# Spreading the experts' weights over the partitions with TensorE instead of through DRAM

## What was changed

The trip through DRAM is gone. VectorE splits the f32 weight into three bf16 parts whose sum is the weight (`WPART`), and eight TensorE products (one per 128 tokens) turn the 24 columns of 3 parts x 8 experts into 24 rows; ScalarE copies them as bf16 (`WROW3`, now 24 x 1,024). For each expert, `spread_weight(e)` multiplies a 24 x 128 matrix of zeros and ones (`ROWS`, which picks the three rows of expert e) by these rows, once per half, in bf16: the f32 weight then stands on all partitions in a bank of `rb`. `weighted(e)` reads it from there, in four operations instead of three. `HG3` has three slots instead of four, and `weighted(e)` and `down(e)` are done one expert earlier where the order allows it.

```diff
--- before.py
+++ after.py
@@ -271,12 +271,11 @@
         HU = ARENA[:, 3072:6144].rearrange("p (h t) -> p h t", h=3)
         WINF = ARENA[:, 6144:6144 + 3 * HID2].rearrange("p (k h) -> p k h", k=3)
 
-        HG3 = ARENA[:, 0:4 * 1536].rearrange("p (s t) -> p s t", s=4)
-        HW3 = ARENA[:, 6144:6144 + 3 * 1536].rearrange("p (s t) -> p s t", s=3)
-        WROW3 = ARENA[:, 10752:10752 + NE * TOK].rearrange("p (e t) -> p e t", e=NE)
-        OUTT = ARENA[:, 18944:19968]
-        WT3 = ARENA[:, 19968:20032]
-        WT3T = ARENA[0:NE * NT, 20032:20160]
+        HG3 = ARENA[:, 0:3 * 1536].rearrange("p (s t) -> p s t", s=3)
+        HW3 = ARENA[:, 4608:4608 + 3 * 1536].rearrange("p (s t) -> p s t", s=3)
+        WROW3 = ARENA[:, 9216:9728].bitcast(BF16)
+        WPART = ARENA[:, 9728:9728 + NT * 3 * NE].rearrange("p (t e) -> p t e", t=NT)
+        OUTT = ARENA[:, 10240:11264]
 
         def SP_OF(p, e):
 
@@ -389,8 +388,7 @@
         s_int = sem("s_int")
         s_win = sem("s_win")
         s_fw = sem("s_fw")
-        s_wcol, s_wdram = sem("s_wcol"), sem("s_wdram")
-        s_wrow = [sem(f"s_wrow{e}") for e in range(NE)]
+        s_wp = sem("s_wp")
         s_hw = sem("s_hw")
         s_pj = sem("s_pj")
         s_acc = sem("s_acc")
@@ -403,8 +401,6 @@
 
 
         scratch = [nc.dram_tensor(f"scratch{i}", (H16 * 6 * DH, TOK), BF16, kind="Internal").ap() for i in range(6)]
-
-        wrows = nc.dram_tensor("wrows", (NE * NT, P), F32, kind="Internal").ap()
 
         block = stack.enter_context(nc.Block())
 
@@ -546,12 +542,6 @@
 
             sp.wait_ge(s_fa, PV_AT[2] + UNITS // 4)
             sp.dma_start(CX, ctx_in).then_inc(s_ldcx, 16)
-            sp.wait_ge(s_wcol, 1)
-            sp.dma_start(wrows, WT3T).then_inc(s_wdram, 16)
-            sp.wait_ge(s_wdram, 16)
-            by_expert = wrows.rearrange("(e t) j -> e (t j)", e=NE)
-            for e in range(NE):
-                sp.dma_start(WROW3[:, e, :], by_expert[e:e + 1, :].to_broadcast([P, TOK])).then_inc(s_wrow[e], 16)
             for c in range(NC):
 
                 sp.wait_ge(s_x, c + 1)
@@ -1113,8 +1103,10 @@
             for k in range(3 * NE):
                 if k == 3 * 3:
 
-                    act.wait_ge(s_fb, ROWS_AT + 1)
-                    nc.scalar.activation(WT3T, bank[(4, 5)[ROWS_AT % 2]][0:NE * NT, 0:P], ACT.Copy).then_inc(s_wcol, 1)
+                    for c in range(NC):
+                        act.wait_ge(s_fb, ROWS_AT + c + 1)
+                        nc.scalar.activation(WROW3[0:3 * NE, half(c)], bank[(4, 5)[(ROWS_AT + c) % 2]][0:3 * NE, :],
+                                             ACT.Copy).then_inc(s_eb, 1)
                 src = ra.take(act)
                 if k >= 4:
 
@@ -1729,13 +1721,27 @@
 
             def weight_rows():
 
+                pe.wait_ge(s_wp, 1)
+                for c in range(NC):
+                    bk = rb.fill(pe)
+                    for i in range(4):
+                        mm = nc.tensor.matmul(bk[0:3 * NE, i * P:(i + 1) * P], WPART[:, 4 * c + i, :], ident,
+                                              start=True, stop=True)
+                    mm.then_inc(s_fb, 1)
                 pe.wait_ge(s_eb, rb.n)
-                bk = rb.fill(pe)
-                nc.tensor.matmul(bk[0:NE * NT, 0:P], WT3, ident, start=True, stop=True).then_inc(s_fb, 1)
+
+            weighted_at = {}
+
+            def spread_weight(e):
+
+                weighted_at[e] = rb.n + NC
+                for c in range(NC):
+                    product(rb, [(ROWS[0:3 * NE, e * P:(e + 1) * P], WROW3[0:3 * NE, half(c)])], s_fb)
 
             def down(e):
 
-                pe.wait_ge(s_hw, 3 * (e + 1))
+                pe.wait_ge(s_hw, NC * (e + 1))
+                pe.wait_ge(s_eb, weighted_at[e])
                 for c in range(NC):
                     nc.tensor.matmul(bank[2 + c][:, :], w("wpj", 2 * e * D, (2 * e + 1) * D),
                                      HW3[:, e % 3, half(c)], start=(e == 0), stop=False)
@@ -1757,8 +1763,12 @@
                     places()
                 if e == 2:
                     weight_rows()
-                for k in DOWN_AT[e]:
-                    down(k)
+                spreads, downs = SPREAD_AT[e], DOWN_AT[e]
+                for i in range(max(len(spreads), len(downs))):
+                    if i < len(spreads):
+                        spread_weight(spreads[i])
+                    if i < len(downs):
+                        down(downs[i])
             down(NE - 1)
             pe.wait_ge(s_ed, rd.n)
             for c in range(NC):
@@ -2345,32 +2355,44 @@
                 link(nc.vector.tensor_tensor(WT8, WT8, RDEN3.to_broadcast([P, NT, NE]), ALU.mult))
 
                 places = rb.take(dve)[:, 0:NT * NE].rearrange("p (t e) -> p t e", t=NT)
-                nc.vector.scalar_tensor_tensor(WT3.rearrange("p (e t) -> p t e", e=NE), places, float(CAP), WT8, ALU.is_lt,
-                                               ALU.mult).then_inc(s_eb, 1)
+                nc.vector.scalar_tensor_tensor(WT8, places, float(CAP), WT8, ALU.is_lt, ALU.mult).then_inc(s_eb, 1)
+                dve.wait_ge(s_eb, rb.n)
+                for i in range(3):
+                    link(nc.vector.tensor_copy(WBF, WT8))
+                    part = nc.vector.tensor_copy(WPART[:, :, NE * i:NE * (i + 1)], WBF)
+                    if i < 2:
+                        link(part)
+                        link(nc.vector.tensor_tensor(WT8, WT8, WPART[:, :, NE * i:NE * (i + 1)], ALU.subtract))
+                part.then_inc(s_wp, 1)
+                rb.n += NC
+
+            done_at = {}
 
             def gated(e):
 
-                if e >= 4:
-                    dve.wait_ge(s_hw, 3 * (e - 3))
+                if e >= 3:
+                    dve.wait_ge(s_hw, NC * (e - 2))
+                    dve.wait_ge(s_eb, done_at[e - 3])
                 for i in range(3):
                     k = 3 * e + i
                     src = rd.take(dve)
                     dve.wait_ge(s_ea, SILU_AT[1] + k + 1)
-                    nc.vector.tensor_tensor(HG3[:, e % 4, i * 512:(i + 1) * 512], src[:, :], RING[:, k % 4, :],
+                    nc.vector.tensor_tensor(HG3[:, e % 3, i * 512:(i + 1) * 512], src[:, :], RING[:, k % 4, :],
                                             ALU.mult).then_inc(s_ed, 1)
 
             def weighted(e):
 
                 if e >= 3:
                     dve.wait_ge(s_pj, e - 2)
-                dve.wait_ge(s_wrow[e], 16)
-                dve.wait_ge(s_ed, HU_AT + 3 * e + 3)
-                nc.vector.tensor_tensor(HW3[:, e % 3, 0:TOK], HG3[:, e % 4, 0:TOK], WROW3[:, e, :],
-                                        ALU.mult).then_inc(s_hw, 1)
                 for c in range(NC):
+                    wgt = rb.take(dve)
                     r = slice(F2 * c, F2 * c + F2)
-                    nc.vector.tensor_tensor(HW3[r, e % 3, TOK:TOK + 512], HG3[r, e % 4, TOK:TOK + 512],
-                                            WROW3[r, e, half(c)], ALU.mult).then_inc(s_hw, 1)
+                    dve.wait_ge(s_ed, HU_AT + 3 * e + 3)
+                    nc.vector.tensor_tensor(HW3[:, e % 3, half(c)], HG3[:, e % 3, half(c)], wgt[:, :],
+                                            ALU.mult).then_inc(s_hw, 1)
+                    nc.vector.tensor_tensor(HW3[r, e % 3, TOK:TOK + 512], HG3[r, e % 3, TOK:TOK + 512],
+                                            wgt[r, :], ALU.mult).then_inc(s_eb, 1)
+                done_at[e] = rb.n
 
             for e in range(NE):
                 gated(e)
@@ -2378,7 +2400,7 @@
                     top2(2)
                 if e == 1:
                     weights()
-                for k in WEIGHTED_AT[e]:
+                for k in SPREAD_AT[e]:
                     weighted(k)
             dve.wait_ge(s_acc, 2)
             nc.vector.tensor_copy(OUTT[:, half(1)], bank[3][:, :]).then_inc(s_ot[1], 1)
@@ -2414,8 +2436,8 @@
 HU_AT = 3 * NC
 ROWS_AT = RB_AT[3] + 2
 
-WEIGHTED_AT = [[], [], [], [0], [1, 2], [3, 4], [5, 6], [7]]
-DOWN_AT = [[], [], [], [], [0], [1, 2], [3, 4], [5, 6]]
+SPREAD_AT = [[], [], [0], [1], [2], [3, 4], [5, 6], [7]]
+DOWN_AT = [[], [], [], [0], [1], [2], [3, 4], [5, 6]]
 
 
 # ---- launch: one core; numpy only lays the data out ----
```

## What the kernel has to compute

```python
scores = softmax(xf @ w_gate)                       # N=1024 tokens, 8 experts
weights, idx = top_k(scores, 2)
pos = (cumsum(one_hot(idx)) * one_hot(idx)).sum(-1) - 1
valid = pos < 512                                    # capacity of an expert
h = einsum('ecd,edf->ecf', exp_x, c_fc)              # 128 -> 384
a, g = split(h, 2); h = silu(a) * g                  # 192 hidden values
exp_out = einsum('ecf,efd->ecd', h, c_proj)          # 192 -> 128
out = (gathered * weights * valid).sum(over the two) 
x = x + tanh(g_ffn[3]) * out
```

## Where the time went without the edit

| | |
|---|---|
| time, median of 3 runs | 746.65 us (746.07 to 747.3) |
| the profiled execution | 746.65 us, its span 744.9 us |
| granted clock of TensorE, mean | 0.967 |
| busy: TensorE (PE) | 688.9 us, 92% |
| busy: VectorE (DVE) | 560.3 us, 75% |
| busy: ScalarE (ACT) | 489.3 us, 66% |
| `gated`, each of 3 per expert (L2359) | 690 ns |
| `weighted`, one of 1,024 columns (L2368), two of 64 x 512 (L2372) | 1,222 ns and 682 ns |
| first instruction of the product that turns the weights (L1734) | starts at 687.88 us |
| loads of `WROW3` from `wrows` | 8, 512.0 KB each, 7.5 us from issue to landing |

### Its profile

How to read it: one execution, slowest core, us unless ns; L and a number is a source line. 1 busy time by engine, 2 the same in 40 slices (tenths; PEclk the granted TensorE clock), 3 DMA queues, 4 the chain that set the end, 5 groups by cost and what they waited for, 6 DMA issues and landing times.

```text
span 744.9 us, 14725 instructions
## 1 busy us (share of the span) xinstructions
PE 688.9 (92%) x4872; PEld 368.8 (50%) x4872; DVE 560.3 (75%) x1749; ACT 489.3 (66%) x1342; POOL 215.0 (29%) x197
## 2 busy tenths in 40 slices
PE   6999999799999998999699999999979999989997
PEld 3655566466566432333245566655335665563332
DVE  4789898779998578677956999976038888845663
ACT  3778894389996688588857999834666666523201
POOL 2614662371444277336713032331000000000000
PEclk9899999899999989999899999999999999999999
DMA  5786000175000000000001600000000000000500
GB/s 204 158 253 259 1 3 1 33 162 127 3 2 2 2 0 1 0 2 0 0 22 45 128 2 2 2 29 1 0 0 1 1 2 1 0 1 1 227 2 28
DMA packets 20987, 31.81 MB, mean 43 GB/s; under 512 B 1648, under 2 KB 17968, under 8 KB 20272
## 3 DMA queue, kind: packets, MB, share of 16 engines
q1 hardware_dynamic: 20912, 30.86, 14.5%
HBM read 23.22 MB, written 7.63 MB: 41 GB/s over the span
## 4 chain that ended last, share of the span: by engine, by line
PE 69%; DVE 16%; ACT 8%; issue 5%; DMA 1%; POOL 1%; DVEq 0%; ACTq 0%; SPq 0%
PE bank L1137 12%; PE bank L1378 9%; DVE RING L1940 5%; PE bank L1408 4%; PE bank L1251 4%; PE bank L1540 4%; PE bank L1238 4%; DVE RING L1952 4%; PE bank L1327 4%; PE bank L1265 3%; PE bank L1527 3%; PE bank L1388 2%; PE bank L1740 2%; PE bank L1713 2%; PE bank L1158 2%
## 5 line engine op out<-in xcount | busy, mean ns | idle before, releaser
L938 ACT ACTIVATE RING<-RING,NMX 128x256 f32<-128x256 f32 x384 | 190.9, 500 | 25.8 <-DVE NMX L1940 24.1
L1940 DVE CUSTOM_DVE_ANT_0 RING<-bank,ADJM 128x256 f32<-128x256 f32 x384 | 145.5, 418 | 19.6 <-PE bank L1327 16.6
L1378 PE MATMUL bank<-W,RING 128*128 128x128 f32 x768 | 118.5, 287 | 5.4 <-ACT RING L950 5.1
L1378 PEld LDWEIGHTS bank<-W,RING 128*128 128x128 f32 x768 | 83.6, 144 | 52.9 <-ACT RING L938 41.5
L1952 DVE COPY RING<-bank 128x512 f32<-128x512 f32 x144 | 98.6, 686 | 5.6 <-PE bank L1378 5.2
L618 POOL TENSOR_TENSOR SUMS<-SUMS,small 128x8 f32<-128x8 f32 x36 | 59.2, 1644 | 127.0 <-ACT RING L938 127.0
L576 POOL TENSOR_TENSOR small<-small 128x2 f32<-128x2 f32 (+2 forms) x17 | 19.4, 1138 | 215.0 <-DVE small L1798 214.9
L938 ACT ACTIVATION_READ_ACCUMULATOR RING<-RING,NMX 128x1 f32 x384 | 72.8, 189 | 0.0
L852 ACT ACTIVATE RING<-bank,NMX 128x512 f32<-128x512 f32 x64 | 43.4, 684 | 39.1 <-DVE NMX L1882 29.2
L1882 DVE TENSOR_REDUCE NMX<-bank 128x1 f32<-128x512 f32 x64 | 39.8, 683 | 31.4 <-PE bank L1238 31.3
L1540 PE MATMUL bank<-ARENA,W 64*128 64x512 f32 x180 | 60.5, 669 | 2.3 <-DVE ARENA L2168 1.9
(11 more groups left out here) (265 smaller groups left out, 1241.3 us busy)
## 6 DMA issues: line engine op xcount, KB each, us to landing
ARENA<-scratch SPq DMA_DIRECT2D x12, 384.0 KB, 7.0
ARENA<-wrows SPq DMA_DIRECT2D x8, 512.0 KB, 7.5
scratch<-ARENA SPq DMA_DIRECT2D x18, 192.0 KB, 2.8
W<-in_weights SPq DMA_DIRECT2D x1, 2564.0 KB, 22.7
ARENA<-scratch SPq DMA_DIRECT2D x12, 192.0 KB, 3.7
scratch<-ARENA SPq DMA_DIRECT2D x18, 128.0 KB, 6.7
W<-in_weights SPq DMA_DIRECT2D x2, 1024.0 KB, 14.3
W<-in_weights SPq DMA_DIRECT2D x1, 1905.5 KB, 15.4
```

The lines of the kernel that those rows point to most:

```text
L938: nc.scalar.activation(P_OF(n)[:, q * S:(q + 1) * S], S_OF(n)[:, q, :], ACT.Exp, bias=NMX[:, 2 * t + q:2 * t + q + 1], scale=-1.0, accum_o ...
L1378: mm = nc.tensor.transpose(bk[:, o:o + P], P_OF(n)[:, i:i + P], ident)
L1940: nc.vector.tensor_tensor_reduce(out=S_OF(n)[:, q, :], in0=SBANK(n)[:, q * S:(q + 1) * S], in1=ADJM[:, b, q, :], scale=-1.0, scalar=BIG, o ...
```

## Timing with the edit

Change in run time: +0.94%.

The changed kernel is slower: the ratio of the times is 1.0094, with a 95% interval of 1.0064 to 1.0124. Medians of 20 runs each are 750.52 us, and 743.94 us for the kernel before. Each ratio here leaves out the runs that lie over 1.5% above the fastest of their kernel, while medians are over all runs. Single runs of the changed kernel spread from 743.58 to 759.6 us, so the cause is read from the last part of the traces and not from whole spans.

The account below looks back on a forecast made before the run. TensorE was taken to bound the changed stretch, with the transfers off its chain. The sum was 746.65 + 3.7 (spreading) + 1.5 (small products) + 0.85 (wait for ScalarE) = 752.7 us, eight times in ten between 750.8 and 754.8.

Parts of the forecast that it names:

- TensorE bounds the stretch: Between 690 and 710 us, TensorE is busy 10.00 of each 10 us at full clock and alone carries the chain.
- The transfers give nothing back: Between 690 and 700 us the eight broadcast loads reach 290 GB/s, yet removing them frees nothing on the chain.
- The way in which the time would not have grown: Added products fall into hidden TensorE gaps and operands are fetched sooner, leaving 746.5 us; chance of within 0.2%: 0.04.
- Sixteen spreading products at 0.23 us, 3.7 us: On TensorE, sixteen bf16 products of 24 rows by 512 columns add 0.23 us each, 3.7 us in all.
- Eight small products instead of one to turn the weights, +1.5 us: On TensorE, eight products of 128 columns replace one that took 0.21 us of the chain, adding 1.5 us.
- TensorE waits until ScalarE has moved the second half of the rows, 0.85 us: Before the first spread: 0.59 us eviction of 512 columns, about 0.14 us TensorE wake-up and some drain, +0.85 us.
- VectorE stays under TensorE: VectorE needs 4.9 us per expert under TensorE's 9; its small operations end about 685 us, before their reader at 687.9.
- Two short waits for the pair of banks: Where two experts are weighted in one turn, two waits for the banks may cost 0.1 us each.

## Review

### Why the prediction was right

The prediction was 752.7 us for 746.65, a longer time because TensorE gets more work where it is the bound. The main cause is just that: the change puts work on TensorE where TensorE doesn't idle, and takes away only transfers that nothing on the path waited for. The stretch meant below runs from the first products of the 64 + 64 stacked rows to the start of ScalarE's last copy of the output. Adding TensorE's new instructions alone to the kernel before, with nobody reading them, lengthened this stretch from 66.26 to 72.31 us and made the kernel slower by a ratio of 1.0088; the full change makes it 72.92 us and 1.0094.

- **TensorE bounds the stretch: right.** Before, the chain of waits had only TensorE in it, busy 10.00 of each 10 us. It stays so, apart from one gap of 0.68 us. In the changed kernel's trace VectorE was busy for 5.5 and 7.3 us of the 10 us that began at 687 and at 707 us.
- **The transfers give nothing back: right.** The kernel before, with the store and all eight loads left out, took 66.26 us for the stretch, to the hundredth what it took with them, though they had moved 290 GB/s. The way in which the time would not have grown, that the new products fall into hidden gaps of TensorE and that it fetches its operands sooner without the transfers, is ruled out by this run and by the one with TensorE's new instructions alone.
- **Sixteen spreading products at 0.23 us, 3.7 us: direction right, size 0.6 us low.** They cost 4.32 us, 0.53 us a pair in most places. The estimate took the time that the trace shows for one instruction less 0.15 us of drain (the end of one product that the next one overlaps), read from f32 products; the spreading products show 379 ns and advance by 0.265, so only 0.11 us overlaps. With 64 columns instead of 512 most pairs took 0.16 us: the 448 columns less saved 0.185 us for each product, 0.41 ns a column, and about 0.10 us a pair doesn't depend on the columns. The Trainium skill, page "TensorE: Matmul & The Clock Gate", section "Back-to-back issue gap", gives N / 2.4 + 2.5 ns for an isolated gap, 216 ns at 512 columns; the slope measured here agrees with its N / 2.4. The 131 ns that the same section gives for a sustained stream at 512 columns is not borne out: at 0.41 ns a column the columns alone take 0.21 us, and no pair of 512 columns here took less than 0.53 us. By that page's section "LDWEIGHTS (loading the stationary operand)", a load of 128 columns takes 107 ns; the trace shows 92 ns for each of these loads. No run here takes the loads away, so whether they are the fixed 0.10 us is not shown.
- **Eight small products instead of one to turn the weights, +1.5 us: right, 1.66 measured.** They are 1.87 us for 0.21.
- **TensorE waits until ScalarE has moved the second half of the rows, 0.85 us: right in mechanism, 0.66 measured as a wait.** The first pair behind it also started 0.07 us slower (counted in the 4.32 above). With the small products moved ahead of 1.87 us of other products, the stretch fell by 0.75 us. The estimate took TensorE's wake-up as 0.14 us and added about 0.12 of drain; here they were 0.05 and 0.02.
- **VectorE stays under TensorE: right.** In the changed kernel its eight linked small operations ended at 678.55 us, and the products that read them began at 681.65. Its weighting takes four operations of 0.68 us.

```profile
678.35 0.20 DVE L2362 CAST ARENA<-small 128x64 f32<-128x64 bf16 x1
681.65 1.93 PE L1728 MATMUL bank<-W,ARENA 128*24 128x128 f32 x16
```

- **Two short waits for the pair of banks where two experts are weighted in one turn, perhaps 0.1 us each (not in the sum): they didn't come.** The second pairs cost 0.54 and 0.53 us like the rest. They are near, though: with products of 64 columns, both pairs lost about 0.2 us to VectorE's release of the bank.

The sum was +6.05 us, and the stretch grew by 6.66. The miss is as large as the low price of the spreading products (0.62 us too little), since the other two misses cancel: the turns were 0.16 us too low and the wait 0.19 too high, which is luck. The absolute median, 750.52 us, lies 0.3 us under the range given (750.8 to 754.8), since the kernel before also had a lower median over 20 runs (743.94 us) than the 746.65 that the sum began from; the ratio times 746.65 is 753.7 us, inside it.

### What to carry to other kernels

Before a transfer is replaced by arithmetic, look at whether anything in the chain of waits waits for it: a broadcast of 4 MB at 290 GB/s was free here, and the 30 more TensorE instructions put in its place, with one wait for ScalarE, cost 6.66 us. Price a short product by its columns at the granted clock plus a fixed cost per group (0.41 ns a column and 0.10 us a pair here), not by the duration of one instruction less a guessed drain. When a product's result must pass through another engine before the next product, put independent products between the two: moving the small products that turn the weights one step earlier shortened the stretch by 0.75 us, in the one run that was profiled.

### What the runs showed that was not expected

Two profiles with spans of 744.9 and 745.2 us hid a difference of 6.66 us. The changed kernel's had a mean granted clock of 0.979 against 0.967, and reached the changed stretch 6.33 us sooner, through code ahead of the change. Two other profiles fit in: at 0.983 (the small products moved earlier) the stretch began at 663.81 us, at 0.969 (the transfers left out) at 670.70. Over the changed kernel's runs, the mean clock went with the time: 743.58 us at 0.983, 747.06 at 0.979, 750.64 at 0.970 and 753.21 at 0.967. The stretch ran at full clock in all these traces (granted clock 1.00), and took 66.26 us in both traces without added work, where the whole times of one kernel scatter by 1% or more.

A pause of TensorE of 0.68 us in the stretch did not lower its clock: the 10 us that hold it show a granted clock of 1.00, as do the slices behind it up to 740 us.
